# A fused decoder layer: residual, query/key and output projections and norms in 13 tiles of 125 tokens in place of 16 batches, with the loops written out

## What was changed

The 1600 tokens are cut into 12 tiles of 125 and one of 100. The residual, its norms, the query and key projections with their norms and rotary products, the output projection, and the normalisation of the cross-attention output work on tiles; five batches make four tiles. The value projection, the attention itself and the query projection of cross-attention stay with the batches and read 100 columns of a ring of 500. Attention results go to a ring of 250 columns, and queries and keys to two buffers by the parity of the batch, in one piece for each batch that a tile touches. Three of five turns (`whole`) make a whole tile; the fourth (`first_half`) makes three projections of a tile and no output projection, and the fifth (`second_half`) makes the other two, an output projection, and the transposes. Batch 0 has no output projection, and the last batch has two. Rotary tables are stored for four tiles. The feed-forward units hold 375, 375, 375 and 475 columns. The run of 44 one-column matmuls is removed, and every loop is written out.

```diff
+TW = 125
+TL = 13
...
-FILL = 44
...
+def rows_of(i):
+    return min(TW, NB * S - i * TW)
+def last_tile(b):
+    return ((b + 1) * S - 1) // TW
+def last_batch(i):
+    return (i * TW + rows_of(i) - 1) // S
+def pieces(i):
+    first, found = i * TW, []
+    for b in range(first // S, last_batch(i) + 1):
+        lo, hi = max(first, b * S), min(first + rows_of(i), (b + 1) * S)
+        found.append((b, lo - b * S, hi - b * S, lo - first))
+    return found
+def ring(b):
+    at = b * S % (2 * TW)
+    first = min(S, 2 * TW - at)
+    return [(at, 0, first)] + ([(0, first, S)] if first < S else [])
+def groups(b):
+    if b == NB - 1:
+        return []
+    p, r = divmod(b, 5)
+    return [(4 * p + r + 1, j) for j in range(5)] if r < 3 else [(4 * p + 4, j) for j in ((0, 1, 2) if r == 3 else (3, 4))]
+def z_tile(b):
+    p, r = divmod(b, 5)
+    return None if r == 3 or b == NB - 1 else 4 * p + (r + 1 if r < 3 else 4)
+def x_tile(b):
+    p, r = divmod(b, 5)
+    i = None if r == 3 else 4 * p + (r + 2 if r < 3 else 5)
+    return i if i is not None and i < TL else None
+def o_tile(b):
+    p, r = divmod(b, 5)
+    i = {0: 4 * p - 1, 1: 4 * p, 2: 4 * p + 1, 3: -1, 4: 4 * p + 2}[r]
+    return i if i >= 0 else None
+def x2_tile(b):
+    p, r = divmod(b, 5)
+    i = {0: 4 * p + 2, 1: 4 * p + 3, 2: TL, 3: 4 * p + 4, 4: 4 * p + 5}[r]
+    return i if i < TL else None
+def o2_tile(b):
+    p, r = divmod(b, 5)
+    return TL - 1 if b == NB - 1 else 4 * p + r - 1 if r else None
...
+def unit_tiles(u):
+    return range(3 * u, 3 * u + 3 if u < 3 else TL)
...
-        xres = sb("xres", [S, NB, DM])
+        xres = sb("xres", [TW, TL, DM])
...
-        ah = carve([128, H, S], F16)
-        al = carve([128, H, S], F16)
+        ah = carve([128, H, 2 * TW], F16)
+        carve = carver(alo)
+        al = carve([128, H, 2 * TW], F16)
...
+        qks = [qk1, qk0]
...
+            def turn(b):
+                new, g = groups(b), 0
+                if len(new) == 5:
+                    after = (0, 1, 2, 1, 0)
+                elif len(new) == 3:
+                    after = (1, 1, 2)
+                else:
+                    after = (1, 3)
+                for (i, j), more in zip(new, after):
+                    w_of(i, j)
+                    for _ in range(more):
+                        p_of(b, g)
+                        g += 1
+                if z_tile(b) is not None:
                     for j in range(5):
...
+                        z_of(z_tile(b), j)
+            for b in range(NB - 1):
...
             def a_hi(b, g):
-                wait(act, "pe_av", b, g + 1)
-                wait(act, "pe_o", b - 1, 1)
-                act.activation(ah[:, 4 * g:4 * g + 4, :], C[g][:, 0:400].rearrange("p (h s) -> p h s", h=4),
-                               ACT.Copy, scale=SA).then_inc(sig["a_ahi"], 1)
+                act.wait_ge(*count("pe_av", b, g + 1))
+                if b > 1:
+                    act.wait_ge(*count("pe_o", (b * S - 2 * TW + S - 1) // TW, 1))
+                for at, lo, hi in ring(b):
+                    ins = act.activation(ah[:, 4 * g:4 * g + 4, at:at + hi - lo],
+                                         C[g][:, 0:400].rearrange("p (h s) -> p h s", h=4)[:, :, lo:hi],
+                                         ACT.Copy, scale=SA)
+                ins.then_inc(sig["a_ahi"], 1)
...
+            def z_back(i, j, bank):
+                n = rows_of(i)
+                dve.wait_ge(*count("pe_zT", i, j + 1))
+                z = bank[:, 0:4 * n].rearrange("p (h s) -> p h s", h=4)
+                for b, lo, hi, at in pieces(i):
+                    if j == 0 and b > 1:
+                        dve.wait_ge(*count("pe_s", b - 2, 4))
+                    c = ropeC[:, 0 if j == 0 else 1, lo:hi].unsqueeze(1).broadcast_to([128, 4, hi - lo])
+                    ins = dve.tensor_tensor(qks[b % 2][:, j, :, lo:hi], z[:, :, at:at + hi - lo], c, ALU.add)
+                    if b < last_batch(i):
+                        st.did(ins)
+                ins.then_inc(sig["d_zT"], 1)
...
+            def turn(b):
+                new = groups(b)
                 row_max(b, (0, 1))
                 row_max(b, (2, 3))
...
+                if b == 0:
                     w_lo(8)
...
+                if len(new) == 5:
+                    for g in range(4):
+                        proj(*new[g])
+                        sums(b, g)
+                        if b == 0 and g == 1:
+                            w_lo(9)
+                    next_stats(b)
+                    proj(*new[4])
+                    a_lo(b, 0)
+                    head_norm(z_tile(b))
+                    next_normed(b)
+                    for g in range(1, 4):
+                        a_lo(b, g)
+                    for g in range(4):
+                        z_back(z_tile(b), g, B[g % 2])
+                        if g == 1 and x_tile(b) is not None:
+                            x_lo(x_tile(b), A[1])
+                    if o_tile(b) is not None:
+                        add_attn(o_tile(b), A[0])
+                    z_back(z_tile(b), 4, B[0])
+                elif len(new) == 3:
+                    for g in range(3):
+                        proj(*new[g])
+                        sums(b, g)
+                    sums(b, 3)
+                    for g in range(4):
+                        a_lo(b, g)
+                else:
+                    proj(*new[0])
+                    sums(b, 0)
+                    next_stats(b)
+                    proj(*new[1])
+                    for g in range(1, 4):
+                        sums(b, g)
+                    head_norm(z_tile(b))
+                    next_normed(b)
+                    if x_tile(b) is not None:
+                        x_lo(x_tile(b), A[0])
+                    add_attn(o_tile(b), A[1])
+                    z_back(z_tile(b), 0, B[1])
+                    for g in range(4):
+                        z_back(z_tile(b), g + 1, B[1])
+                        a_lo(b, g)
...
-            def project(b, j):
-                if j == 0:
-                    wait(pe, "d_xlo", b, 1)
-                    wait(pe, "d_x1", b - 2, 1)
-                elif j >= 2:
-                    wait(pe, "d_u", b, j - 1)
-                n = 0
+            def project(i, j):
+                m, at, n = rows_of(i), i % 4 * TW, 0
                 for xp, wp in ((xh, wqh), (xh, wql), (xl, wqh)):
                     for k in range(KT):
-                        ins = pe.matmul(A[j % 2][0:S, :], xp[:, k, :], wp[:, j, k, :], start=(n == 0), stop=(n == 11))
+                        ins = pe.matmul(A[j % 2][0:m, :], xp[:, k, at:at + m], wp[:, j, k, :],
+                                        start=(n == 0), stop=(n == 11))
                         n += 1
-                ins.then_inc(sig["pe_qkv"], 1)
-            def z_turn(b, g):
-                wait(pe, "g_z", b, g + 1)
-                if g < 2:
-                    wait(pe, "a_pT", b - 1, 3 + g)
-                else:
-                    wait(pe, "d_zT", b, g - 1)
+                ins.then_inc(sig["pe_qk"], 1)
+            def values_of(b):
+                at, n = b * S % (4 * TW), 0
+                for xp, wp in ((xh, wqh), (xh, wql), (xl, wqh)):
+                    for k in range(KT):
+                        ins = pe.matmul(A[1][0:S, :], xp[:, k, at:at + S], wp[:, 5, k, :], start=(n == 0), stop=(n == 11))
+                        n += 1
+                ins.then_inc(sig["pe_v"], 1)
+            def z_turn(i, j, bank):
+                n = rows_of(i)
+                pe.wait_ge(*count("g_z", i, j + 1))
                 for h in range(4):
-                    ins = pe.transpose(B[g % 2][:, h * S:(h + 1) * S], zb[:, g, h * D:(h + 1) * D], ident[0:S, 0:S])
+                    ins = pe.transpose(bank[:, h * n:(h + 1) * n], zb[0:n, j, h * D:(h + 1) * D], ident[0:n, 0:n])
                 ins.then_inc(sig["pe_zT"], 1)
...
-            def project_out(b, between=None):
-                n = 0
-                pe.wait_ge(d_wlo, 5)
+            def project_out(i, b, bank, between=None):
+                m, at, n = rows_of(i), i % 2 * TW, 0
                 for g in range(4):
                     if between and g > 0:
                         between(g - 1)
-                    wait(pe, "a_ahi", b, g + 1)
-                    wait(pe, "d_alo", b, g + 1)
+                    if last_batch(i) == b:
+                        pe.wait_ge(*count("a_ahi", b, g + 1))
+                        pe.wait_ge(*count("d_alo", b, g + 1))
                     for h in range(4 * g, 4 * g + 4):
                         for ap, part in ((ah, 0), (ah, 1), (al, 0)):
-                            ins = pe.matmul(A[0][0:S, :], ap[:, h, :], wohl[:, g, part, h % 4, :], start=(n == 0), stop=(n == 47))
+                            ins = pe.matmul(bank[0:m, :], ap[:, h, at:at + m], wohl[:, g, part, h % 4, :],
+                                            start=(n == 0), stop=(n == 47))
                             n += 1
```

(163 more changed lines are left out.)

1050 lines of the change are left out of this document (535 added, 515 removed).

## The computation

```python
# x: (16, 100, 512); ctx: (16, 361, 512)
h = layernorm(x)
q, k, v = split(h @ w_qkv.T)            # 16 query heads, 4 key and 4 value heads of 128
q, k = layernorm_per_head(q, k)         # with gain and bias, then rotary embedding
a = causal_softmax(q @ k.T / sqrt(128)) @ v
x = x + a @ w_o.T                       # 2048 -> 512
h = layernorm(x)                        # cross attention, 32 heads of 16
q, (k, v) = h @ Wq.T, ctx @ (Wk, Wv).T
x = x + softmax(rms(q) @ rms(k).T / 4) @ v
h = layernorm(x)                        # feed forward with ternary weights
x = x + (silu(h @ up.T) * (h @ gate.T)) @ down.T
```

## Where the time went without the edit

| | before |
|---|---|
| median time | 1445.12 us (1444.58 to 1445.48, 3 runs) |
| profiled execution: own time | 1444.46 us |
| profiled execution: span | 1442.6 us |
| TensorE matmul busy | 1383.5 us, 96% of the span |
| VectorE busy | 843.9 us, 59% |
| ScalarE busy | 650.5 us, 45% |
| GpSimd busy | 308.0 us, 21% |
| chain that ended last | PE 90%, DVE 5%, issue 3%, ACT 1%, DMA 1% |
| granted TensorE clock | 0.992 of full speed |

### One profiled run, no edit

The page is one execution under the profiler, slowest core; times in us unless marked ns, Lnnn a source line. Parts: engine busy times, 40 slices in busy tenths (PEclk is TensorE's granted clock), DMA queues, the critical chain, the costliest instruction groups (busy, mean ns, idle before and its releaser), DMA issues.

```text
span 1442.6 us, 31737 instructions
## 1 busy us (share of the span) xinstructions
PE 1383.5 (96%) x11512; PEld 895.8 (62%) x11512; DVE 843.9 (59%) x2080; ACT 650.5 (45%) x1452; POOL 308.0 (21%) x296
## 2 busy tenths in 40 slices
PE   7799999999999999799999999999999788999997
PEld 6566666666666666556666666666666544555554
DVE  5977777777777777734444444454544687444433
ACT  3533333333333333436666666666666422232322
POOL 0244444444444444211111111111121000000000
PEclk9899999999999999999999999999999999999999
DMA  9200000000000000311111111211111440000000
GB/s 330 71 1 0 0 0 0 0 0 0 0 0 0 0 0 1 129 54 56 43 42 42 42 42 51 74 44 42 42 42 52 176 146 1 24 0 23 0 24 24
DMA packets 22283, 58.44 MB, mean 41 GB/s; under 512 B 1272, under 2 KB 9464, under 8 KB 19036
## 3 DMA queue, kind: packets, MB, share of 16 engines
q1 hardware_dynamic: 22236, 57.81, 12.1%
HBM read 54.53 MB, written 3.28 MB: 40 GB/s over the span
## 4 chain that ended last, share of the span: by engine, by line
PE 90%; DVE 5%; issue 3%; ACT 1%; DMA 1%; POOL 0%; DVEq 0%; SPq 0%; ACTq 0%; POOLq 0%
PE A L1407 21%; PE A L1326 17%; PE A L1377 12%; PE C L1631 9%; PE C L1431 6%; PE B L1448 5%; PE C L1364 3%; PE C L1345 3%; PE A L1646 2%; PE B L1646 2%; PE B L1416 2%; PE B L1337 2%; PE B L1357 1%; PE C L1304 1%; DVE qk L977 1%
## 5 line engine op out<-in xcount | busy, mean ns | idle before, releaser
L1407 PE MATMUL A<-wxh,arena 128*122 128x512 f16 x768 | 198.1, 381 | 0.0
L1631 PE MATMUL C<-arena 128*128 128x400 f16 x1024 | 185.3, 335 | 5.1 <-DVE arena L978 5.0
L1326 PE MATMUL A<-arena,xh 128*100 128x512 f16 x768 | 181.6, 379 | 2.6 <-DVE arena L1043 1.8
L1377 PE MATMUL A<-arena,stageb 128*100 128x512 f16 x768 | 175.8, 379 | 0.7 <-ACT arena L557 0.7
L391 POOL TENSOR_TENSOR region<-tb,ub 100x512 f32<-100x512 f32 x80 | 101.7, 1271 | 308.6 <-DVE ub L828 308.6
L414 POOL TENSOR_TENSOR arena<-arena,region 100x512 f32<-100x512 f32 (+1 forms) x64 | 66.0, 1063 | 425.7 <-DVE region L941 425.7
L1631 PEld LDWEIGHTS C<-arena 128*128 128x128 bf16 x1024 | 100.6, 98 | 79.9 <-issue 8.6
L510 ACT ACTIVATE region<-C,negm 100x100 f32<-100x100 f32 x256 | 84.4, 348 | 138.8 <-DVE negm L867 138.8
L573 ACT ACTIVATE arena<-C 122x1600 f32<-122x1600 f32 x96 | 144.4, 1504 | 4.6 <-PE C L1431 2.6
L1326 PEld LDWEIGHTS A<-arena,xh 128*100 128x100 f16 x768 | 94.4, 125 | 69.9 <-issue 3.2
L1377 PEld LDWEIGHTS A<-arena,stageb 128*100 128x100 f16 x768 | 94.0, 125 | 62.8 <-ACT arena L557 1.1
(11 more groups left out here) (173 smaller groups left out, 2270.0 us busy)
## 6 DMA issues: line engine op xcount, KB each, us to landing
stageb<-in_wffn SPq DMA_DIRECT2D x16, 768.0 KB, 4.7
arena<-in_ctxt SPq DMA_DIRECT2D x16, 722.0 KB, 4.6
stageb<-in_wffn SPq DMA_DIRECT2D x6, 1024.0 KB, 4.9
arena<-in_wqkv SPq DMA_DIRECT2D x4, 1024.0 KB, 14.7
out_x<-xres SPq DMA_DIRECT2D x16, 200.0 KB
arena<-in_wx SPq DMA_DIRECT2D x3, 1024.0 KB, 8.3
wxh<-in_wffn SPq DMA_DIRECT2D x3, 1024.0 KB, 5.0
wxl<-in_wffn SPq DMA_DIRECT2D x3, 1024.0 KB, 4.8
```

Of the source, the lines that this page charges most:

```text
L1326: ins = pe.matmul(A[j % 2][0:S, :], xp[:, k, :], wp[:, j, k, :], start=(n == 0), stop=(n == 11))
L1377: ins = pe.matmul(A[0][0:S, :], ap[:, h, :], wohl[:, g, part, h % 4, :], start=(n == 0), stop=(n == 47))
L1407: ins = pe.matmul(A[(par + n) % 2][0:rows, :], lhs, wp[:, 0 if n == 0 else 1 if n < 4 else 2, k, :], start=(i == 0), stop=(i == 11))
L1631: ins = pe.matmul(C[2 * (e % 2) + half][:, 0:UB * S], wf[:, 3 * (e // 4) + half, k, (e % 4) * 128:(e % 4 + 1) * 128], part[:, k, :], start ...
```

## Forecast, written ahead of the run

The prediction took TensorE to set the pace where the change acts; 73 - 15 - 8 - 2 - 3 - 3 + 5 = 47 us gained gives 1398 us, with 1380 to 1420 us as the range.

## Measured

| | before | after |
|---|---|---|
| median time | 1445.3 us (1444.58 to 1450.49, 4 runs) | 1405.78 us (1404.14 to 1407.01, 4 runs) |
| span of the profiled execution | 1442.6 us | 1403.8 us |
| TensorE matmul busy | 1383.5 us | 1318.3 us |
| VectorE busy | 843.9 us | 786.3 us |
| granted clock, mean | 0.992 | 0.982 |

A forecast was written before the change was run, and what follows sets the result against it.

The forecast's parts named there:

- The main cause: Self-attention on TensorE: three tiles fewer remove 39 us of query and key projections and 31 us of output projections.
- Fewer transposes of cross-attention outputs: Cross-attention outputs: fewer transposes of them gain perhaps 3 us.
- The half turns: Turns sharing one tile's projections: fewer matmuls to cover the softmax-weight chain, 5 us of waits per pair, 15 us lost.
- Turn 0: First turn: loses its output projection as cover while VectorE still makes low halves of weights, 8 us lost.
- Whole turns: Turns that make a whole tile: pieces on VectorE cost 3 us.
- The rotary tables: Start of the kernel: larger rotary tables delay it by 2 us.
- The smaller first feed-forward unit: Feed-forward part, in a stretch with 20 us of TensorE idle: about 3 us of work moves to the last unit.
- The output projection ahead of cross-attention: Before cross-attention: it covers some of the 5.4 us idle from 560 to 600 us, a gain of 5 us.
- The rival: Matmul stream: odd row counts and offsets or instruction fetching slow it 6%, costing 83 us, near 1480 us; slower 0.04.

## Review

### Why the prediction was right about the main cause and wrong about the start and the end

The forecast was 1398 us, in a range from 1380 to 1420 us; the time is 1405.78 us, against 1445.3 us. Direction and range held, and the gain was 39.5 us where 47 us was forecast. By the traces the start and the end together cost 13.1 us more than forecast; an output projection that proved worth 4.7 us more than forecast made up a third of that, and this was luck.

**The main cause.** Three token tiles fewer take 180 projection and 144 output-projection matmuls away from an engine that has no idle time: from 90 to 300 us of the kernel before TensorE was busy for all of the 210 us. A group of 12 takes 2.59 us and a group of 48 takes 10.36 us, with 100 rows and with 125 alike. The forecast of 39 + 31 = 70 us for them was right: with the same number of matmuls issued again, the changed kernel took 1478.94 us, 69 to 74 us more, and was 2.3% slower than the kernel before. VectorE's busy time had fallen by 58 us too, and gave nothing by itself.

**Fewer transposes of cross-attention outputs, forecast 3 us gained.** Cross-attention as a whole fell by 1.9 us; no run takes the transposes alone.

**The half turns, forecast 15 us given back.** A turn takes one batch through self-attention, and these are the pairs of turns that share the projections of one tile, three in the first and two in the second. The forecast was that their fewer matmuls do not cover the chain of row maximum, exponential and product behind the softmax weights. The three pairs took 53.0, 51.4 and 49.7 us, together 154.1 us. Six old turns of 35.13 us less 15 projections and three output projections would be 210.8 - 38.9 - 31.1 = 140.8 us, so 13.3 us went back. The size was right, but the chain that was named is only part of it. TensorE's waits for the products of softmax weights are 7.6 us, all in the first half turns, and the order of the work decides them: with all softmax weights finished ahead of the third projection's rotary product, each first half turn took 18.6 us in place of 20.7 to 22.2, and the time fell to 1398.27 us. Of the rest, 5.7 us can be read in the second half turns: two waits of 2.0 us for the normalised residual of the next tile, and 1.7 us in which 12 matmuls ran at a lower granted clock after one of them. No run changes that wait alone.

**Turn 0, forecast 8 us given back.** The first turn loses its output projection, which was to leave VectorE's low halves of weights uncovered. It took 37.1 us. Its 38.8 us of before less an output projection of 10.4 are 28.4 us, so 8.7 us went back. Here too the size was right and the account was not complete. TensorE waited 6.5 us, 4.6 us more than before: 4.1 us for VectorE's rotary product, ahead of the third projection, and 2.4 us for GpSimd and VectorE ahead of the transposes of keys and queries, where the output projection had stood. The 4.1 us stand ahead of where an output projection would have come. By the trace they come from ScalarE: its last high half of the output weights waited 9.93 us for a low half from VectorE, and the exponentials stood behind it, so that they began 11.1 us into the turn in place of 4.5. No run changes that order alone. Another 2.9 us go with a lower granted clock (0.89 in the turn in place of 0.97): the first scores took 5.2 us in place of 4.1, and the third and fourth projections 7.1 us in place of 5.4. With 44 one-column matmuls back ahead of it, the turn took 37.5 us and the kernel 1406.35 us, so their removal is not the cause.

**Whole turns, forecast 3 us given back.** Eight of them took 35.61 us in place of 35.13, 3.8 us in all. The forecast put this down to more pieces on VectorE; that was not it, as TensorE was busy throughout. In its transposes it is the tokens that stream: a group of four took 0.43 us with 125 tokens and 0.34 with 100, and a turn has six such groups, 0.5 us. That the size came near was luck.

**The rotary tables, forecast 2 us: this step failed.** The first scores came 10.8 us later. The forecast priced the tables by their size and by VectorE's products. What cost the time was the number of rows: a transfer of 125 rows went out on 5 DMA engines, so the loads of the first microseconds moved 0.96 MB in 4 us where 1.69 MB had passed before. VectorE waited until 20.7 us for the tables, and TensorE for VectorE. With the same tables padded to 128 rows the first scores started at 61.6 us, against 61.0 us before the change, and the kernel took 1395.91 us. So what is left of the larger tables, their bytes and VectorE's wider products, comes to 0.5 us net. The first tile of the residual is a load of 125 rows too, and VectorE began on it at 5.7 us in place of 4.0; no run loads it otherwise.

**The end: this term was missing.** The forecast put nothing for the stores. From the last transposes to the end it took 11.9 us in place of 7.6. It is the same cause, a row count that few engines can share: with each store split into 112 and 13 rows, that stretch took 7.4 us and the kernel 1401.94 us.

**The smaller first feed-forward unit, forecast 3 us given back.** The feed-forward part up to its last transposes grew by 1.7 us. Writing out the loops alone had shortened this part by 2.1 us in the kernel before, so the new units may cost up to 3.8 us, an estimate; no run separates the two.

**The output projection ahead of cross-attention, forecast 5 us gained.** From the scores of batch 15 to cross-attention it took 51.3 us in place of 50.6, with 10.4 us more of output projection in it. So 9.7 us were gained: a wait of 7.5 us for the low halves of the cross-attention weights is gone, as by the trace the projection runs meanwhile; no run tests it alone. This term was too small by half: the forecast read 5.4 us of idle time from a stretch that ended at 600 us, inside that wait, which lasted to 602.2 us.

The measured terms are 70 + 1.9 - 13.3 - 8.7 - 3.8 - 10.8 - 4.3 - 1.7 + 9.7 = 39.0 us, beside 38.8 us between the spans. The terms are read from the same two traces, so the sum shows that no stretch is left out, and not that each has the cause named. The rival, that fetching the written-out instructions or odd row counts slow the matmul stream, did not come: the kernel before with only its loops written out took 0.9978 of its time (0.9963 to 0.9994), and a group of 12 matmuls at offsets of 125 takes the same 2.59 us. Of the loops' 3 us the traces place 2.1 us in the feed-forward part; what makes them there stays open.

### What to carry to other kernels

Where a matmul's time goes by the columns that stream, fill the other side up: 125 rows of stationary data cost what 100 do (2.59 us for 12 matmuls of 512 columns), and the gain can be counted in matmuls before anything is built. Then check two things that the count does not show: whether the turns that lost matmuls still cover the chain of the other engines, in the order in which those engines work, and into how many equal parts the new row count lets a transfer be split. Pad or split transfers to a multiple of 16 rows (128 and 112 rows here), above all the first loads and the last stores; the two were worth about 10 and 4 us of 1406. Also look for steps in which the larger tile itself streams: transposes of 125 tokens took a quarter more than those of 100.

### What the runs showed of the hardware that was not expected

- A transfer of 100 rows used 10 DMA engines, of 125 rows 5, of 112 rows 16, of 13 rows 13, counted by the small packets of the last four stores in three traces, with one for each engine used. 750 KB of tables on 5 engines slowed everything that was queued with them, from 1.69 to 0.96 MB in 4 us; with the tables as 128 rows it was 1.70 MB.
- 1.5 MB of instruction loads in a fully written-out program, in place of 0.5 MB, cost nothing measurable; the time was 0.2% lower.
- A short wait can cost nearly as much again in granted clock, and need not. After a wait of 2.0 us in the first pair of half turns 12 matmuls took 4.28 us in place of 2.59; after the same wait in the second pair they took 2.59 us.
